# Combining the two expert banks of the last stage by row tile and scattering the result rows

**Profile.** One profiled execution on the slowest core, in us unless ns is written; L12 is line 12 of the kernel. 1 busy time (PEld: TensorE's weight loads), 2 busy tenths in 40 slices (PEclk: granted clock), 3 DMA queues, 4 the chain that ended last, 5 costly groups with the idle time before them and its releaser, 6 DMA issues. The chain is left out here.

```text
span 1867.2 us, 31644 instructions
## 1 busy us (share of the span) xinstructions
PE 1589.1 (85%) x9860; PEld 1165.4 (62%) x9860; DVE 959.6 (51%) x1950; ACT 701.6 (38%) x1610; POOL 557.4 (30%) x638
## 2 busy tenths in 40 slices
PE   1993077999999787797999999858999999898994
PEld 0551045888888455556999999744555555655662
DVE  8330098767676386451000000169999999542233
ACT  0230055565656233443211112164555555431331
POOL 6777601101010131151000000036555555133133
PEclk6997588999999898898999999968999999998997
DMA  9900011010000600557566552076555555619985
GB/s 291 308 16 6 6 43 23 13 23 15 19 11 1 146 16 1 223 146 245 213 235 237 201 196 99 21 215 171 159 156 156 156 154 150 214 41 285 345 277 183
DMA packets 131143, 252.87 MB, mean 135 GB/s; under 512 B 35344, under 2 KB 52596, under 8 KB 126572
## 3 DMA queue, kind: packets, MB, share of 16 engines
q1 hardware_dynamic: 91692, 171.81, 27.7%
q0 software_dynamic: 39360, 79.86, 15.3%
HBM read 196.03 MB, written 55.52 MB: 135 GB/s over the span
## 5 line engine op out<-in xcount | busy, mean ns | idle before, releaser
L1998 PE MATMUL acc<-prod,ohy 128*64 128x256 f32 x1056 | 248.9, 386 | 7.7 <-DVE prod L2116 7.7
L2042 ACT ACTIVATE ohy<-oh,RECS 128x64 f32<-128x64 f32 x704 | 187.0, 336 | 151.7 <-PE acc L1998 151.7
L1998 PEld LDWEIGHTS acc<-prod,ohy 128*64 128x64 f32 x1056 | 138.4, 138 | 132.2 <-issue 70.7
L1975 POOL DMA_INDIRECT rows<-up_dram,idx x176 | 167.0, 949 | 144.1 <-DVE prod L2116 101.9
L272 POOL DMA_INDIRECT rec_dram<-recs,pos x157 | 160.2, 1020 | 60.0 <-issue 48.9
L2001 PE MATMUL acc<-prod,ohy 128*64 128x256 f32 x704 | 177.4, 395 | 0.0
L1752 DVE TENSOR_SCALAR FT<-y_ps,b2T 128x188 f32<-128x188 f32 x32 | 13.2, 414 | 317.8 <-PE y_ps L1701 317.8
L1689 PE MATMUL hid_ps<-FT,W 128*128 128x188 f32 x1024 | 167.0, 324 | 0.7 <-ACT FT L1726 0.7
L2116 DVE TENSOR_TENSOR prod<-w_ps,rows 128x768 f32<-128x768 f32 x176 | 166.3, 945 | 0.0
L1689 PEld LDWEIGHTS hid_ps<-FT,W 128*128 128x128 f32 x1024 | 164.6, 191 | 0.9 <-issue 0.9
L1701 PE MATMUL y_ps<-hid,W 128*128 128x188 f32 x1024 | 164.5, 323 | 0.0
(11 more groups left out here) (380 smaller groups left out, 2631.6 us busy)
## 6 DMA issues: line engine op xcount, KB each, us to landing
W<-in_L_ffn_w SPq DMA_DIRECT2D x16, 4096.0 KB, 16.0
bankW_sp<-in_L_ffn_W_sp SPq DMA_DIRECT2D x2, 4096.0 KB, 24.4
xin<-zeros SPq DMA_DIRECT2D x31, 256.0 KB
h_dram<-h3e SPq DMA_DIRECT2D x22, 256.0 KB, 4.4
h<-h_dram SPq DMA_DIRECT2D x22, 256.0 KB, 2.7
QF<-q_dram SPq DMA_DIRECT2D x20, 250.0 KB, 4.2
xin_sp<-zeros SPq DMA_DIRECT2D x17, 256.0 KB
xin_fq<-zeros SPq DMA_DIRECT2D x17, 256.0 KB
```

The lines of the kernel that those rows point to most:

```text
L1975: pool.indirect_dma_start(out=rows[:, t, :], out_offset=None, in_=up_dram, in_offset=bass.IndirectOffsetOnAxis(ap=idx[:, par, t:t + 1], ax ...
L1998: upper = lambda m: nc.tensor.matmul(acc[0:HALFB, bank, :].rearrange("p (b c) -> p b c", c=MUL)[:, m:4:3 - m, :], ohs[:, 1 + m, :], pr[:, ...
L2042: last = nc.scalar.activation(ohy[:, t % OHY, i, :], oh[:, par, t, :], ACT.Copy, scale=RECS[:, bass.ds(BATCH * g + t, 1), 4 + i])
```

**Timings so far.**

| what | value |
|---|---|
| three timed executions | 1868.47, 1872.91, 1874.66 us; median 1872.91 us |
| profiled execution, its own time | 1869.13 us |
| its span | 1867.2 us |
| mean granted TensorE clock | 0.929 of full speed |
| busy share of the span: TensorE, VectorE, ScalarE, GpSimd | 85%, 51%, 38%, 30% |
| DMA traffic, mean rate | 252.87 MB, 135 GB/s |
| last stage (`experts1`) in the span | from 1692 us to the end |

**Reference program.**

```python
def _bank_residual(x2, Wr, br, W1, b1, W2, b2):
    probs = softmax(x2 @ Wr + br)                     # 8 experts
    expert = argmax(probs);  gate = probs[expert]
    # every row goes through its own expert (512 -> 256 -> 512);
    # the capacity (5120 rows) is never reached by 1250 rows
    y = gelu(row @ W1[expert] + b1[expert]) @ W2[expert] + b2[expert]
    return y * gate

y = gelu(x2 @ Ws1 + bs1) @ Ws2 + bs2                  # shared part
y = y + _bank_residual(x2, ..._sp)                    # first bank
y = y + _bank_residual(x2, ..._fq)                    # second bank
x = x + y
```

**Change tried.** The rows sent to the slots get 8 more numbers: the node's two gates and its number. A slot that no node fills carries a number from NODES on. Each row tile brings these numbers with it. The first bank's biased rows are scattered straight to their nodes in a DRAM array `y_first`. X with the shared part is scattered to the second bank's slots (`x_slots`). For each tile of the second bank, `experts1` loads that tile's rows of `x_slots`, gathers its nodes' rows of `y_first`, adds both with the gates, adds the tile's own rows, and scatters the sum to the output. In these scatters a row whose number is beyond the last node is dropped. The first row tile is asked for in `tail`; of ten bias loads that were asked for in `tail` two stay there, and eight follow in `experts1` behind the loads of row tiles 1 to 3. The row ring has 4 places where it had 5. The front of the program fills `x_slots` and the end of `y_first` too. The diff, cut to its core:

```diff
 HID0 = 2048
 MC0 = HID0 // 128
 
+EXTRA = 8
+WIDE_ROW = DIM + EXTRA
 FF1 = 256
 TT1 = (NODES + EXPERTS * (LANES - 1)) // LANES
 ROWS1 = TT1 * LANES
@@ -114,18 +116,20 @@
     up_dram = dram("up_dram", (NODES, DIM))
     xin0 = dram("xin0", (EXPERTS * ROWS0 + 2 * NODES, DIM))
     yout0 = dram("yout0", (EXPERTS * ROWS0, DIM))
-    xin1 = {b: dram("xin1_" + b, (ROWS1, DIM)) for b in BANKS}
-    yout1 = {b: dram("yout1_" + b, (ROWS1, DIM)) for b in BANKS}
+    xin1 = {b: dram("xin1_" + b, (ROWS1, WIDE_ROW)) for b in BANKS}
+    x_slots = dram("x_slots", (ROWS1, DIM))
+    y_first = dram("y_first", (NODES + 128, DIM))
 
     with top:
         sb = tile_in(top)
-        X = sb("X", [P, TILES, DIM])
+        X128 = sb("X", [128, TILES, DIM])
+        X = X128[0:P]
         FT = sb("FT", [128, KC, NODES])
         ident = sb("ident", [128, 128])
         ones = sb("ones", [128, 128])
         before = sb("before", [128, 128])
         earlier = sb("earlier", [128, 128])
-        zeros = sb("zeros", [128, DIM])
 ...
+                        for target in (x_slots, y_first[NODES:NODES + 128, :]):
+                            zeros_in += fill_zeros(sp, target, zeroed)
 ...
-                        nc.gpsimd.memset(zeros[:], 0.0).then_inc(consts, 1)
+                        nc.gpsimd.iota(zeros[:, DIM + 4:WIDE_ROW], pattern=[[0, 4]], base=NODES, channel_multiplier=1,
+                                       allow_small_or_imprecise_dtypes=True)
 ...
                         sp.wait_ge(experts_ready, 1)
+                        sp.wait_ge(sent, 16 * TILES)
+                        load_rows(sp)
 ...
                                        allow_small_or_imprecise_dtypes=True).then_inc(reversed_ready, 1)
+                        nc.gpsimd.iota(nodeF[:], pattern=[[P, TILES]], base=0, channel_multiplier=1,
+                                       allow_small_or_imprecise_dtypes=True).then_inc(numbered, 1)
                         pool.wait_ge(bs2_in, 16)
                         for t in range(TILES):
                             pool.wait_ge(normed, t + 1)
                             nc.gpsimd.tensor_tensor(X[:, t, :], X[:, t, :], bs2[:], ALU.add).then_inc(shifted_x, 1)
                         pool.wait_ge(slots_ready, 1)
+                        pool.wait_ge(tagged, 3)
                         for t in range(TILES):
                             pool.indirect_dma_start(
                                 out=xin1[BANKS[0]], out_offset=bass.IndirectOffsetOnAxis(ap=slots[:P, 2 * t:2 * t + 1], axis=0),
 ...
-                            nc.scalar.activation(N[:, t, :], X[:, t, :], ACT.Identity, scale=rstd[:, t:t + 1],
+                            act.wait_ge(turned_m, 2 * min(TILES, (t + 1) // 2 + 1))
+                            nc.scalar.activation(N[:, t, 0:DIM], X[:, t, :], ACT.Identity, scale=rstd[:, t:t + 1],
                                                  bias=shift[:, t:t + 1]).then_inc(normed, 1)
 ...
 
+                        dve.wait_ge(turned_m, 2 * TILES)
+                        nc.vector.tensor_copy(N[:, :, DIM:DIM + 2], top_of[:].rearrange("p (t b) -> p t b", b=2)).then_inc(tagged, 1)
+                        nc.vector.memset(N[:, :, DIM + 2:DIM + 4], 0.0).then_inc(tagged, 1)
+                        dve.wait_ge(numbered, 1)
 ...
             def load_first(sp):
-                for n in range(RING):
+                for n in range(2):
                     load_b1(sp, n)
-                    load_b2(sp, n)
 
             return (RING, (b1_in, b1B, load_b1), (b2_in, b2B, load_b2)), load_first
 
-        def experts1(expertI, first, space, N_rows, slots_of_second, biases, picks, result):
-            STORES = 3
+        def row_ring(stack):
+
+            ROWS, EARLY = 4, 1
+            sb = tile_in(stack)
+            rows_in = sems_in(stack)(*[f"rows_in{u}" for u in range(ROWS)])
+            xe = [sb(f"xe{u}", [128, WIDE_ROW]) for u in range(EARLY)]
+
+            def load_rows(sp, n):
+                rows = slice((n % TT1) * LANES, (n % TT1 + 1) * LANES)
+                sp.dma_start(xe[n % ROWS][:], xin1[BANKS[n // TT1]][rows, :]).then_inc(rows_in[n % ROWS], 16)
+
+            def load_first(sp):
+                for n in range(EARLY):
+                    load_rows(sp, n)
+
+            return (ROWS, EARLY, rows_in, xe, load_rows), load_first
+
+        def experts1(expertI, first, space, N_rows, slots_of_second, biases, ring, result):
+            ROWS, EARLY, rows_in, xe, load_rows = ring
+            KEPT, RESTS, FIRSTS = 4, 6, 4
             RING, (b1_in, b1B, load_b1), (b2_in, b2B, load_b2) = biases
 ...
-                added, result_stored = sems_in(st)("added", "result_stored")
+                kept_sent = sems_in(st)(*[f"first_sent{u}" for u in range(KEPT)])
+                firsts_in = sems_in(st)(*[f"first_rows{u}" for u in range(FIRSTS)])
+                rests_in = sems_in(st)(*[f"rest_rows{u}" for u in range(RESTS)])
+                result_sent = sems_in(st)(*[f"result_sent{u}" for u in range(RESTS)])
+                rest_sent, based, weighed, gates_in, ids_in = sems_in(st)(
+                    "rest_sent", "rows_based", "rows_weighed", "gates_in", "ids_in")
                 x_turned, x_moved, hid_done, hid_biased, hid_ready, hid_turned, hid_moved, y_done, y_moved = sems_in(st)(
                     "x_turned", "x_moved", "hid_done", "hid_biased", "hid_ready", "hid_turned", "hid_moved", "y_done", "y_moved")
-                xe = [sb(f"xe{u}", [128, DIM]) for u in range(RING)]
+                xe.extend(sb(f"xe{u}", [128, WIDE_ROW]) for u in range(EARLY, ROWS))
+                gates, nodeI = sb("gates_of_row", [128, TT1, 2]), sb("node_of_row", [128, N], I32)
                 flat = FT[:].rearrange("p k n -> p (k n)")
-                ye = [flat[:, DIM * u:DIM * (u + 1)] for u in range(STORES)]
-                xT = flat[:, STORES * DIM:(STORES + 2) * DIM].rearrange("p (b k n) -> p b k n", b=2, k=KC)
 ...
+                ye = [flat[:, DIM * u:DIM * (u + 1)] for u in range(KEPT)]
+                xT = flat[:, KEPT * DIM:(KEPT + 2) * DIM].rearrange("p (b k n) -> p b k n", b=2, k=KC)
+                hid = flat[:, (KEPT + 2) * DIM:(KEPT + 3) * DIM].rearrange("p (b n) -> p b n", b=2)
+                hidT = flat[:, (KEPT + 3) * DIM:(KEPT + 4) * DIM].rearrange("p (b m n) -> p b m n", b=2, m=FC)
+                rest = [X128[:, u, :] for u in range(RESTS)]
+                of_first = [X128[:, RESTS + u, :] for u in range(FIRSTS)]
                 turn_ps, hid_ps = pb("turn_ps", [128, 2, 512]), pb("hid_ps", [128, 2, 512])
                 back_ps, y_ps = pb("back_ps", [128, 2, 512]), pb("y_ps", [128, 2, 512])
                 with nc.Block() as block:
@@ -2533,14 +2572,32 @@
                         def rows_of(n):
                             if n == TT1:
                                 sp.wait_ge(sent, 16 * TILES)
-                            if n >= RING:
-                                sp.wait_ge(x_turned, n - RING + 1)
-                            rows = slice((n % TT1) * LANES, (n % TT1 + 1) * LANES)
-                            sp.dma_start(xe[n % RING][:], xin1[BANKS[n // TT1]][rows, :]).then_inc(rows_in[n % RING], 16)
+                            sp.wait_ge(x_turned, n - ROWS + 1)
+                            sp.wait_ge(ids_in, n - ROWS + 1)
+                            if n - ROWS >= TT1:
+                                sp.wait_ge(gates_in, n - ROWS + 1 - TT1)
+                            load_rows(sp, n)
+
+                        def rest_of(n):
+                            if n == TT1:
+                                sp.wait_ge(rest_sent, 16 * TILES)
+                            i = n - TT1
+                            if i >= RESTS:
+                                sp.wait_ge(result_sent[i % RESTS], 16 * (i // RESTS))
+                            sp.dma_start(rest[i % RESTS], x_slots[i * LANES:(i + 1) * LANES, :]).then_inc(rests_in[i % RESTS], 16)
+
+                        for n in range(EARLY, ROWS):
+                            load_rows(sp, n)
+                        for n in range(RING):
+                            if n >= 2:
+                                load_b1(sp, n)
+                            load_b2(sp, n)
 
                         for n in range(N + 3):
-                            if n < N:
+                            if ROWS <= n < N:
                                 rows_of(n)
+                            if TT1 <= n - 3:
+                                rest_of(n - 3)
                             if RING <= n - 1 < N:
                                 sp.wait_ge(hid_biased, n - RING)
                                 load_b1(sp, n - 1)
@@ -2553,16 +2610,9 @@
                                 if e == 0:
                                     sp.wait_ge(sent, 16 * TILES)
                                 load_second(sp, (e, e + 1))
-                        for t in range(TILES):
-                            sp.wait_ge(added, TILES + t + 1)
```

(150 more changed lines are left out.)

6 lines of the change are left out of this document (2 added, 4 removed).

**Effect.** New time over old: 1.0033, so close to no change.

| | before | after |
|---|---|---|
| median of 39 executions each | 1874.85 us | 1879.83 us |
| lowest to highest | 1864.21 to 1878.62 us | 1870.51 to 1890.41 us |
| profiled execution, its own time | 1869.13 us | 1883.98 us |
| its span | 1867.2 us | 1882.4 us |

The ratio after to before is 1.0033, 95% interval 1.0023 to 1.0044.

The account below looks back on a forecast made before the run. The prediction took TensorE to set the pace, busy throughout both windows at 4.1 us a row tile. Its terms, 19.5 + 0.5 - 4 = 16 us off 1872.9, gave 1857 us, between 1848 and 1869.

Parts of the forecast that it names:

- some 7 us of DMA work: First bank: scatter of X (2.6 MB), less 1.9 MB saved, plus bias loads (1.6 MB), at 341 GB/s some 7 us more.
- The end: Behind the last matmul: about 6 us in place of a serial end of 25.5 us, a gain of 19.5 us.
- Waits from traffic: Both banks: 4 us of TensorE waits from added DMA traffic, not more, because the rings hold several tiles.
- the full DMA that the prediction named: Second bank: a tile costs some 1.33 MB in 4.1 us, 325 GB/s against 284; the DMA share comes near 1.
- The rival that was named: Second bank: VectorE waits for late gathers, 17 tiles take 5.6 us instead of 4.1, about 1879 us; slower overall: 0.08.
- The first row tile, asked for earlier: Start of the last stage: gain of at most about 1 us, since TensorE turns tile 1 before multiplying tile 0.

**Why the prediction was wrong.**

Forecast were 1857 us and a gain of 16 us; measured were 1879.8 us and a loss of 5.

- **The main cause: the bias loads that were moved, priced by their bytes and not by their time in the sync queue.** The change asks for eight bias loads in the last stage that were asked for ahead of it. The prediction counted them as 1.6 MB (they are 1.7), a part of some 7 us of DMA work, of which 4 us were to become waits; the queue's time was put at nothing. Moved alone into the kernel before, these loads cost 11.7 us (ratio 1.0072, 1.0048 to 1.0095); taken back in the changed kernel, they gave 9.3 us (1879.8 to 1870.5). Each reads its expert's number into a register first, and the eight kept the queue from 1696.3 to 1713.0 us, some 2 us each. Behind them stood the first weights of the second bank and row tile 4, asked for at 1716.9, landed at 1725.9: TensorE waited 14.7 us.
- **Queue or bytes.** Eight dummy loads with the same reads but 0.13 MB, put into the kernel that has its biases early, cost 10.7 us (1870.5 to 1881.2), and the DMA engines fell to a share of 0.68 where they are at 1.01 otherwise. So the queue's time is enough for the whole loss. It is not the only thing that costs: the full bytes with the reads taken out, which still kept the queue for 7.7 us, cost 5.4 us (1870.5 to 1875.9). How much of that is bytes is open.
- The Trainium skill, "DMA: Bandwidth & Descriptors", section "Issuing engines are not separate DMA queues", calls the sequencer time to initiate a DMA "usually small relative to the DMA itself". The trace differs for these eight loads, their register reads counted in: they kept the sync queue for 16.6 us, while 1.7 MB at the 341 GB/s of the first bank's window before is 5 us, an estimate. Without the reads the queue was kept for 7.7 us. Their price could have been read beforehand: in the trace of before the same loads are issued 1.1 to 3.4 us apart ahead of the stage, where TensorE still works on the shared part.
- **The end: right in kind, 5.8 us short.** The prediction replaced the 25.5 us behind the last matmul by "about 6 us": an addition, a weighted addition, an issue, a landing. That chain took what was said: with the biases early, from the last matmul at 1849.4 to the start of GpSimd's drain at 1855.0, 5.6 us. The drain is the instruction that closes an engine's part of a block. Missing was that one, 5.85 us in every version whose last work is GpSimd's scatter. Before, GpSimd's drain ran from 1857.0 to 1865.7 us beside the last additions and stores, and the sync queue ended the kernel at 1867.2. The end shrank by 13.8 us, not 19.5. With the last three scatters left out, the drain ran beside the last matmuls and the time fell by 10.8 us more, to 1859.7.
- **Waits from traffic: underrated.** With all biases early, from the first matmul of the stage to the last it takes 155.8 us (1693.6 to 1849.4) against 146.6 (1695.1 to 1841.7), 9.2 us more where 4 were allowed for everything. TensorE's idle time in it rose from 2.9 to 8.3 us, in pieces of up to 1.1 us (3.3 us for row tiles, 2.3 for ScalarE); the rest is in longer matmul records. Most of it lies in two places: row tiles 14 to 19, around the change of bank, and 28 to 33, at the end, come up to 5.7 us apart instead of 4.1. At the end the DMA engines are at a share of 0.97 where they were at 0.53, so there the full DMA that the prediction named did come, late in the bank and not throughout. That this makes the waits fits the rows but was not isolated: gathers asked for a tile earlier took VectorE's waits for them from 13.6 to 1.2 us and the time by 0.08%, within the error, and the last tiles stayed late with the DMA share at 0.99. The row ring of four places, the wider rows and the new scatters were not tried singly.
- **The sum as it came out:** 1874.9 - 13.8 (end) + 9.2 (between the matmuls) = 1870.3, where 1870.5 was measured with the biases early; + 9.3 (late biases) = 1879.8. The two terms in the middle are read from one trace of each kernel, 6 and 8 us below the medians, so an agreement to 0.2 us is luck. Of the 21 us between the forecast gain and the measured loss, 9.3 are the late biases, 5.7 the drain and 5.2 the waits.
- **The rival that was named** (VectorE waits in order for gathers and every tile of the second bank takes 5.6 us) gave 1879 us, near the measured time by luck. It is not what happened: most tiles of the second bank still came every 4.1 us, and removing these waits changed nothing that can be told from noise.
- **Small terms:** the DMA fills added at the front cost nothing that shows; the last of GpSimd's indirect DMAs there starts at 226.3 us after and at 227.2 before. The first row tile, asked for earlier, was to give at most 1 us. TensorE's wait for it fell from 4.6 to 1.0 us and the next wait grew from 2.3 to 3.5; it was not tried alone.

**What to carry to other kernels.**

Here a load that needs a register read first kept its queue 1.8 us in a busy stretch at 16 KB (14.0 us for eight), hardly less than the 2.1 us at 131 to 262 KB (16.6 us). Before moving such loads from a stretch in which their queue is idle to one in which the queue feeds the bound engine, count the queue's time for them and ask what stands behind them in order. When a change makes another engine the last to finish, look at how that engine closes: its drain may have been hidden so far. And read the DMA share where the new traffic will run: here the last tiles had half their DMA time free before, and wide windows after hide that it is used up there.

**What was not expected of the hardware.**

- GpSimd's closing drain took 5.69 to 5.85 us at the end of the changed kernels although the windows show no traffic any more, and 3.74 us after 157 indirect DMAs at 228 us; VectorE's at the end took 0.76 to 0.79 us. The Trainium skill, "VectorE: DVE Perf Modes", section "The DRAIN you can't avoid", gives the drains of a kernel's preamble and postamble as about 12 ns on all five engines. The sync engine's 7 ns before is of that order; GpSimd's, which closes a block here, is hundreds of times that, and the measurement decides.
- Bias loads that all broadcast one and the same DRAM row were slow per packet: the 2 KB packets of their queue took 163 ns on average, where they took 85 ns in the run that differs in this alone (the row of the tile's number). The two took 1883.1 and 1875.9 us, but their intervals (1.0029 to 1.0074 and 1.0004 to 1.0035) still touch.
- The read of one expert's number into a register took the sync engine 0.27 us at the median late in the stage and up to 1.95 us among the late bias loads.
